# A graph network's second node pass: batch norm's shift as a bias of Exp, and the exponential linear unit in three VectorE operations

## Chip, cores and metric

The kernel runs on one core of one Trainium2 chip. The metric is the device time of one execution in microseconds (us). One core has TensorE (PE: matrix products and transposes through a product with the identity), VectorE (DVE), ScalarE (ACT), GpSimd (POOL), SyncE (SP, which issues DMAs here) and 16 DMA engines.

## What is computed

Four graph layers follow each other, each with a residual and a layer norm. The change lies in the third layer, and in the pass that also carries out the fourth for all nodes. `x` has 50,000 nodes with 128 features; there are 12,500 edges.

```python
def elu(x):
    return jnp.where(x > 0, x, jnp.expm1(x))
def batchnorm_train(x, gamma, beta):
    mean = jnp.mean(x, axis=0)
    var = jnp.mean((x - mean) ** 2, axis=0)
    return gamma * (x - mean) * jax.lax.rsqrt(var + BN_EPS) + beta
# third layer; agg is a mean over incoming edges, zero for nodes without any
z = jnp.concatenate([x, agg], axis=1)
return elu(batchnorm_train(z @ W2 + b2, g2, be2))
# around it
x = _layernorm(x + layer3(x))
x = _layernorm(x + layer4(x))     # layer4: segment_sum(w * x[row]) @ W.T + b
```

## The kernel before

The nodes lie in 56 groups of 7 x 128 rows (`NG` = 56, `G` = 7). The nodes with incoming edges are worked on apart, in 14 groups of edges (`EG` = 14). Every engine has its own program written out by hand; they meet at semaphores. `step` makes a counter, `wait(engine, step, step.done(q))` waits until group q has passed that step, `prev` and `prev2` stand for the groups q-1 and q-2.

The second node pass (functions `p2_...`) treats all 56 groups as if no edge came in. For each group, with two buffers (`u` = 0, 1):

- SP loads the rows x (`p2_load`), four groups ahead, and later stores the result (`p2_store`). During the first 14 groups it also loads two blocks, `Z` and `YS`, for the last stage.
- PE transposes x to columns (`p2_transpose`, L950) into the PSUM buffer `acc` or `pY`; ACT copies it to SBUF (`p2_keep`, L1375).
- PE multiplies it by `w2s`, the weight matrix with batch norm's scale folded in (`p2_product`, L960), into the same PSUM buffer. Batch norm's shift is put there first, by a product of three bf16 rows of the shift (`bias3`, whose sum has nearly fp32's precision) with ones (L957). Features lie on partitions here, nodes along the free dimension.
- ACT computes the exponential (`p2_exp`, L1349).
- DVE computes min(exp, 1) + x (`p2_low`, L1867), then max(z, 0) + that (`p2_high`, L1872). This is x + elu(z) + 1; the 1 falls away when rows are centred.
- PE multiplies by the centring matrix `Cm` and by a column of the last bias (`p2_centre`, L968 and L969), which also turns the columns back to rows, in `pX` or `pZ`. ACT sums squares and takes the root of the variance (`p2_square`, L1358 to L1363). DVE makes the second variance and adds the bias (`p2_var`, L1876; `p2_sum`, L1884). ACT takes the last root (`p2_root`, L1368, L1370), and POOL multiplies by it (`p2_out`, L660).

In the loop the engines are staggered: PE does the product of q+2, the transpose of q+3 and the centring of q+1; ACT the exponential of q+2, the copy of q+3, the root of q, the squares of q+1; DVE low and high of q+1, variance and sum of q. A transpose of q+3 waits for high of q+1, whose buffer it overwrites. Between group 13 and group 14 stands `boundary(3, D)`, a stop in which rows of edge sums that cross tiles are put right.

Ahead of the edge part of the fourth layer, DVE works out batch norm's scale and shift (`bn2c`, two columns), PE spreads the scale over a matrix (L942) and turns the shift into a row (L943), and DVE cuts this row into three bf16 parts (`split`, L1493 to L1497). SP brings them to three partitions through memory (`load_bias`).

Of the kernel before, what the change touches and what calls it, by code (L numbers as in the profile page):

```python
# [38 lines left out]
P = 128  # L39
D = 128  # L40
G = 7
# [61 lines left out]
def build(nc, x, xT, edge_attr_T, dst1, src, weight, W_conv_T, b_conv, W_aggr, b_aggr, W_l1, b_l1,  # L103
          W1, b1, g1, be1, W2, b2, g2, be2, W3_T, b3, out):
    f32, i32, f16, bf16 = mybir.dt.float32, mybir.dt.int32, mybir.dt.float16, mybir.dt.bfloat16
    ALU = mybir.AluOpType
    ACT = mybir.ActivationFunctionType
# [3 lines left out]
    with ctx:  # L111
        def sb(name, shape, dt=f32):
            return ctx.enter_context(nc.sbuf_tensor(name, shape, dt))
# [7 lines left out]
        def dram(name, shape, dt=f32):  # L121
            return nc.dram_tensor(name, shape, dt, kind="Internal").ap()

        def scratch(i):
            return WK[:, i, :].rearrange("p (k f) -> p k f", k=G)


        x2_dram = dram("x2_dram", (NG + 4, P, G * D))
        parts_dram = dram("parts_dram", (3, 3, D), bf16)
        lookup_dram = dram("lookup_dram", (NPAD, 2))  # L130
        table = [dram("sums0", (EPAD, CW))] + [dram(f"sums{n}", (EPAD, D)) for n in (1, 2, 3)]
        xdT_dram, zdT_dram = dram("xdT_dram", (EG, P, G * P)), dram("zdT_dram", (EG, P, G * P))
# [5 lines left out]
        WK = sb("WK", [P, 12, G * D])  # L138
# [11 lines left out]
        bn1c, bn2c = sb("bn1c", [P, 2]), sb("bn2c", [P, 2])  # L150
        S1, S2 = sb("S1", [P, EG]), sb("S2", [P, EG])
        bnw = sb("bnw", [P, 6])
        bias3 = sb("bias3", [3, D], bf16)
        b3parts = sb("b3parts", [3, D], bf16)
        ones3 = sb("ones3", [3, P], bf16)
# [63 lines left out]
        def tiles(t):  # L219
            return t[:, 0:G * D].rearrange("p (k f) -> p k f", k=G)  # L220
# [59 lines left out]
        def edge_steps(*names):  # L280
            out_ = {}
            for k in names:
# [24 lines left out]
        d2_x, d2_p, d2_st = [sem("d2_x0"), sem("d2_x1")], [sem("d2_p0"), sem("d2_p1")], [sem("d2_stored0"), sem("d2_stored1")]  # L307
        gram_sums = sem("gram_sums")
        p2 = {k: step("p2_" + k, 1 if k in ("T", "v", "t", "r7", "s", "o") else 0)
              for k in ("T", "xT", "mm", "exp", "v", "t", "r4", "r7", "sq", "ln", "sd", "w", "lnw", "rho", "s", "o")}  # L310

        p2_x, p2_st = [sem("p2_x0"), sem("p2_x1")], [sem("p2_stored0"), sem("p2_stored1")]
        d3_l = [sem("d3_sums0"), sem("d3_sums1")]
# [6 lines left out]
        def wait(eng, st, value):  # L320
            eng.wait_ge(st.sem if isinstance(st, (Step, Chain)) else st, value)
# [35 lines left out]
        def _(sp):  # L357
# [45 lines left out]
            def load_bias(n, row_parts, to):  # L403

                sp.dma_start(parts_dram[n:n + 1, :, :], row_parts).then_inc(bias_st, 16)
                sp.wait_ge(bias_st, 16 * (n + 1))
                sp.dma_start(to[0:3, :], parts_dram[n, :, :]).then_inc(bias_l, 16)
# [121 lines left out]
            sp.wait_ge(d2_st[0], 16 * EG // 2)  # L529
            sp.wait_ge(d2_st[1], 16 * EG // 2)  # L530
            bn_done2.passed(sp)
            load_bias(2, parts, bias3)
            for u in (0, 1):
                sp.dma_start(WK[:, u, :], x2_dram[u, :, :]).then_inc(p2_x[u], 16)
            with sp.Fori(0, EG // 2) as i:
# [155 lines left out]
        def _(pe):  # L691
# [247 lines left out]
            mm(pY[:, 0:1], w2a[:, :], GM[:, D:D + 1], start=True, stop=True)  # L939
            mm(pY[:, 1:2], GP, ones[:, 0:1], start=True, stop=True).then_inc(gr_q.sem, 1)  # L940
            bn_t[1].passed(pe)
            mm(pX[:, 0:D], ones[:, :], SCD, start=True, stop=True)  # L942
            mm(pY[0:1, 0:D], bn2c[:, 1:2], ident[:, :], start=True, stop=True).then_inc(bn_b[1].sem, 1)  # L943
            bn_done[1].passed(pe)

            def p2_transpose(q, h, u):
# [6 lines left out]
            def p2_product(q, u):  # L953
                wait(pe, p2["xT"], p2["xT"].done(q))
                z = p2_z[u]
                for a, b in ((0, 4), (4, G)):
                    mm(z[:, a * P:b * P].rearrange("f (k n) -> f k n", n=P), bias3[0:3, :],  # L957
                       ones3[0:3, :].unsqueeze(1).broadcast_to([3, b - a, P]), start=True, stop=False, skip_group_check=True)
                for a, b in ((0, 4), (4, G)):
                    last = mm(z[:, a * P:b * P], w2s[:, :], WK[:, 6 + u, a * P:b * P], start=False, stop=True, skip_group_check=True)  # L960
                last.then_inc(p2["mm"].sem, 1)

            def p2_centre(q, u):
# [25 lines left out]

            h_rows(0, 0)  # L990
            each_group(pe, loop_h)
            pe.wait_ge(bias_l, 48)
            p2_transpose(0, 0, 0)
            p2_transpose(1, 0, 1)
            p2_product(0, 0)
# [36 lines left out]
        def _(act):  # L1032
# [313 lines left out]
            def p2_exp(q, u):  # L1346
                wait(act, p2["r7"], p2["r7"].prev2(q))
                wait(act, p2["mm"], p2["mm"].done(q))
                A(scratch(4 + u), tiles(p2_z[u]), ACT.Exp).then_inc(p2["exp"].sem, 1)  # L1349

            def p2_square(q, u):
                wait(act, p2["w"], p2["w"].prev(q))
# [21 lines left out]
                wait(act, p2["T"], p2["T"].prev(q + 1))  # L1374
                A(scratch(6 + u), tiles(p2_z[u]), ACT.Copy).then_inc(p2["xT"].sem, 1)  # L1375

            act.wait_ge(bias_st, 48)
            p2_keep(0, 0)
            p2_keep(1, 1)
            p2_exp(0, 0)  # L1380
# [52 lines left out]
        def _(dve):  # L1433
            chain = [0]

            def link(ins):

                chain[0] += 1
                ins.then_inc(vlink, 1)
                dve.wait_ge(vlink, chain[0])  # L1440
# [50 lines left out]
            def split(row_, to):  # L1491

                link(dve.tensor_copy(to[:, 0, :], row_))  # L1493
                link(tt(rest, row_, to[:, 0, :], ALU.subtract))
                link(dve.tensor_copy(to[:, 1, :], rest))
                link(tt(rest, rest, to[:, 1, :], ALU.subtract))
                link(dve.tensor_copy(to[:, 2, :], rest))  # L1497
# [333 lines left out]
            dve.sem_inc(bn_t[1].sem, 1)  # L1831
            bn_b[1].passed(dve)
            link(tt(w2s[:, :], w2a[:, :], pX[:, 0:D], ALU.mult))
            split(pY[0:1, 0:D], parts)
            dve.sem_inc(bn_done[1].sem, 1)

            def elu_sum(st, q, exp_, high, x_T):
# [26 lines left out]

            def p2_low(q, u):
                wait(dve, p2["exp"], p2["exp"].done(q))
                stt(out=scratch(4 + u), in0=scratch(4 + u), scalar=1.0, in1=scratch(6 + u), op0=ALU.min, op1=ALU.add)\  # L1867
                    .then_inc(p2["v"].sem, 1)

            def p2_high(q, u):  # L1870
                wait(dve, p2["v"], p2["v"].done(q))
                stt(out=scratch(4 + u), in0=tiles(p2_z[u]), scalar=0.0, in1=scratch(4 + u), op0=ALU.max, op1=ALU.add).then_inc(p2["t"].sem, 1)  # L1872

            def p2_var(q, u):
                wait(dve, p2["sd"], p2["sd"].done(q))
# [98 lines left out]
```

## Time and profile before

| | us |
|---|---|
| median of 3 runs | 1961.98 |
| lowest, highest | 1959.83, 1964.37 |
| the profiled execution's own time | 1962.88 |
| its span, first to last instruction | 1961.1 |
| PE busy | 1317.2 |
| DVE busy | 1236.7 |
| ACT busy | 1071.4 |
| POOL busy | 843.0 |

An average over the span says little here, as the stages have different limits. The second node pass runs from about 1445 us of the span to about 1795 us. The rows further down are from it, but for a few that show what a kind of operation takes elsewhere. A matmul's end is modelled in the profile. "idle before" in the groups, and the number in brackets in an order of time, is the time in which that engine stood still before the instruction, with what ended it.

### The profile page before, as it was taken

To read this page: it belongs to the slowest core of one execution; us is meant where nothing else is said; L and a number is where in the kernel's file an instruction comes from. 1 tells how busy PE (TensorE), PEld (TensorE's weight loads), DVE (VectorE), ACT (ScalarE), POOL (GpSimd) and SP (SyncE) were. 2 spreads that over 40 slices of the span, in tenths; PEclk is the share of its full clock that TensorE was granted. 3 is DMA by queue.
4 is the path that set the end of the run, shared out by engine and by line. 5 is a ranking of instruction groups with operands and counts; after the bars stand their busy time and mean duration, and the time that the engine had idled before them with its cause. 6 is when DMAs were issued, how large, how long until landed. Compare 5 with 4: busy or idle time off the path is not lost. (4 is left out here: it accounts for less than half of the span.)

```text
span 1961.1 us, 33612 instructions
## 1 busy us (share of the span) xinstructions
PE 1317.2 (67%) x7732; PEld 1053.5 (54%) x7732; DVE 1236.7 (63%) x4754; ACT 1071.4 (55%) x4475; POOL 843.0 (43%) x856
## 2 busy tenths in 40 slices
PE   3775566766466564677566645676999899998430
PEld 1443455665465553455465544455878687786420
DVE  6664776765566645988588862224647677776760
ACT  1333444665466642554567742225867677777970
POOL 4773673000644405455475515551113233332776
PEclk9986777999677876878888877888999999998565
DMA  3112443444566645656356549983249655554321
GB/s 85 47 47 74 141 141 104 125 131 127 86 113 116 132 102 82 137 123 118 102 164 172 167 140 150 142 152 67 76 143 310 202 152 150 154 156 139 92 80 38
DMA packets 222266, 244.20 MB, mean 125 GB/s; under 512 B 21129, under 2 KB 177942, under 8 KB 222218
## 3 DMA queue, kind: packets, MB, share of 16 engines
q1 hardware_dynamic: 200138, 205.85, 33.7%
q0 software_dynamic: 22080, 37.82, 16.4%
q8 instruction: 16, 0.26, 0.1%
q14 instruction: 32, 0.26, 0.0%
HBM read 145.88 MB, written 98.98 MB: 125 GB/s over the span
## 5 line engine op out<-in xcount | busy, mean ns | idle before, releaser
L592 POOL DMA_INDIRECT GS<-sums,IX x294 | 289.4, 984 | 117.4 <-issue 85.5
L592 POOL DMA_INDIRECT GS<-in_x,IX x196 | 201.5, 1028 | 75.9 <-issue 52.2
L660 POOL TENSOR_TENSOR GS<-WK,pn 128x896 f32<-128x896 f32 x56 | 113.7, 2031 | 237.2 <-ACT pn L1370 237.2
L762 PE MATMUL acc<-XM 128*128 128x129 f32 x784 | 122.0, 317 | 132.6 <-DVE XM L1599 132.6
L762 PEld LDWEIGHTS acc<-XM 128*128 128x128 f32 x784 | 111.0, 225 | 147.2 <-DVE XM L1599 147.2
L1040 ACT ACTIVATE WK<-WK 128x128 f32<-128x128 f32 x490 | 144.1, 295 | 58.1 <-DVE WK L1581 44.3
L1040 ACT ACTIVATE WK<-pX 128x128 f32<-128x128 f32 x350 | 91.2, 292 | 90.5 <-PE pX L756 56.1
L756 PEld LDWEIGHTS pX<-wM,WK 128*128 128x128 f32 x700 | 117.3, 260 | 26.7 <-issue 26.7
L756 PE MATMUL pX<-wM,WK 128*128 128x128 f32 x700 | 129.3, 357 | 0.0
L685 POOL DMA_INDIRECT out<-YS,OUTI x98 | 103.1, 1052 | 50.4 <-issue 28.3
L622 POOL DMA_INDIRECT sums<-LR,REPI x4 | 4.0, 1010 | 267.5 <-issue 173.0
L771 PE MATMUL pY<-WK 128*128 128x128 f32 x392 | 69.9, 350 | 72.8 <-DVE WK L1671 72.8
L1574 DVE RECIPROCAL small<-small 128x7 f32<-128x7 f32 x141 | 27.6, 196 | 138.6 <-ACT small L1053 53.8
L592 POOL DMA_INDIRECT GS<-lookup_dram,IX x98 | 94.7, 966 | 39.5 <-issue 28.1
L771 PEld LDWEIGHTS pY<-WK 128*128 128x128 f32 x392 | 65.3, 259 | 75.2 <-issue 75.2
L697 PE MATMUL pX<-bias,ones 3*128 3x512 bf16 (+1 forms) x128 | 46.3, 452 | 83.1 <-ACT WK L1253 43.4
L1816 DVE TENSOR_SCALAR GS<-GS,RC 128x128 f32<-128x128 f32 x98 | 20.8, 299 | 125.2 <-DMA GS<-sums,IX 125.2
L1581 DVE SCALAR_TENSOR_TENSOR WK<-pX,small,cB 128x128 f32<-128x128 f32 x350 | 95.0, 343 | 1.8
L1040 ACT ACTIVATION_READ_ACCUMULATOR WK<-WK 128x1 f32 x490 | 91.5, 187 | 0.0
L968 PE MATMUL pX<-Cm,WK 128*128 128x128 f32 x406 | 88.9, 310 | 0.0
L968 PE MATMUL pZ<-Cm,WK 128*128 128x128 f32 x392 | 85.9, 310 | 0.0
L1591 DVE TENSOR_SCALAR WK<-WK,small 128x128 f32<-128x128 f32 x392 | 83.4, 294 | 0.2 <-issue 0.2
(362 smaller groups left out, 4053.3 us busy)
## 6 DMA issues: line engine op xcount, KB each, us to landing
WK<-x_dram SPq DMA_DIRECT2D x60, 448.0 KB, 4.0
WK<-in_xT SPq DMA_DIRECT2D x58, 448.0 KB, 5.5
x_dram<-WK SPq DMA_DIRECT2D x56, 448.0 KB, 5.3
out<-GS SPq DMA_DIRECT2D x56, 448.0 KB, 3.2
sums<-PT SPq DMA_DIRECT2D x42, 448.0 KB, 3.0
WK<-sums SPq DMA_DIRECT2D x28, 448.0 KB, 5.3
sums<-PT SPq DMA_DIRECT2D x14, 462.0 KB, 4.2
XM<-sums SPq DMA_DIRECT2D x14, 462.0 KB, 3.8
```

What stands on the lines that cost most here:

```text
L592: pool.indirect_dma_start(GS[:, u, k, 0:width], None, rows_of, bass.IndirectOffsetOnAxis(ap=IX[:, u, k:k + 1], axis=0)).then_inc(gathered[ ...
L660: pool.tensor_tensor(GS[:, u, :, 0:D], scratch(10 + u), pn[:, u, 4, :].unsqueeze(2).broadcast_to([P, G, D]), ALU.mult)\
L685: pool.indirect_dma_start(out, bass.IndirectOffsetOnAxis(ap=OUTI[:, t:t + 1], axis=0), YS[:, t, :], None, bounds_check=NODES - 1, oob_is_e ...
L697: mm(to[:, a * D:b * D].rearrange("p (k f) -> p k f", f=D), ones3[0:3, :], row_parts[0:3, :].unsqueeze(1).broadcast_to([3, b - a, D]), sta ...
L756: last = mm(tiles(to)[:, k, :], WK[:, u, k * P:(k + 1) * P], wM[:, :], start=False, stop=True, skip_group_check=True)
L762: last = mm(acc[:, 0, 0:D + 1], XM[:, k, 0:D], XM[:, k, 0:D + 1], start=False, stop=False, skip_group_check=True)
L771: last = mm(pYt[:, k, :], scratch(M)[:, k, :], scratch(EQF)[:, k, :], start=True, stop=True)
L968: mm(rows_[:, k, :], scratch(4 + u)[:, k, :], Cm[:, :], start=True, stop=True)
L1040: last = A(junk[:, k, 0:D], src_t[:, k, :], ACT.Square, accum_out=ss[:, k:k + 1])
L1574: dve.reciprocal(r, sd).then_inc(st.sem, 1)
L1581: last = stt(out=scratch(2 + u)[:, k, :], in0=tiles(of)[:, k, :], scalar=R1[:, k:k + 1], in1=cB[:, :], op0=ALU.mult, op1=ALU.add)
L1591: last = ts(scratch(4 + u)[:, k, :], scratch(2 + u)[:, k, :], R2[:, k:k + 1], None, ALU.mult)
```

## The change

The shift is no longer put into PSUM. The product alone lies there, z without shift; ACT adds the shift as the exponential's bias, a column. With s the shift, low becomes min(exp(z + s), 1) + s + x, in two DVE operations with a semaphore between them, and high becomes max(z, -s) + that; `low2` is the column -s. The matmuls of the bias, the row of the shift, its cutting into three and its way through memory go.

```diff
@@ sync
             bn_done2.passed(sp)
-            load_bias(2, parts, bias3)
...
@@ tensor
             bn_t[1].passed(pe)
-            mm(pX[:, 0:D], ones[:, :], SCD, start=True, stop=True)
-            mm(pY[0:1, 0:D], bn2c[:, 1:2], ident[:, :], start=True, stop=True).then_inc(bn_b[1].sem, 1)
+            mm(pX[:, 0:D], ones[:, :], SCD, start=True, stop=True).then_inc(bn_b[1].sem, 1)
...
                 for a, b in ((0, 4), (4, G)):
-                    mm(z[:, a * P:b * P].rearrange("f (k n) -> f k n", n=P), bias3[0:3, :],
-                       ones3[0:3, :].unsqueeze(1).broadcast_to([3, b - a, P]), start=True, stop=False, skip_group_check=True)
-                for a, b in ((0, 4), (4, G)):
-                    last = mm(z[:, a * P:b * P], w2s[:, :], WK[:, 6 + u, a * P:b * P], start=False, stop=True, skip_group_check=True)
+                    last = mm(z[:, a * P:b * P], w2s[:, :], WK[:, 6 + u, a * P:b * P], start=True, stop=True)
...
-            pe.wait_ge(bias_l, 48)
@@ scalar
-                A(scratch(4 + u), tiles(p2_z[u]), ACT.Exp).then_inc(p2["exp"].sem, 1)
+                A(scratch(4 + u), tiles(p2_z[u]), ACT.Exp, bias=bn2c[:, 1:2]).then_inc(p2["exp"].sem, 1)
...
-            act.wait_ge(bias_st, 48)
@@ vector
-            split(pY[0:1, 0:D], parts)
+            link(ts(low2, bn2c[:, 1:2], -1.0, None, ALU.mult))
...
             def p2_low(q, u):
                 wait(dve, p2["exp"], p2["exp"].done(q))
-                stt(out=scratch(4 + u), in0=scratch(4 + u), scalar=1.0, in1=scratch(6 + u), op0=ALU.min, op1=ALU.add)\
-                    .then_inc(p2["v"].sem, 1)
+                ts(scratch(4 + u), scratch(4 + u), 1.0, bn2c[:, 1:2], ALU.min, ALU.add).then_inc(p2["c"].sem, 1)
+                wait(dve, p2["c"], p2["c"].done(q))
+                tt(scratch(4 + u), scratch(4 + u), scratch(6 + u), ALU.add).then_inc(p2["v"].sem, 1)
 
             def p2_high(q, u):
                 wait(dve, p2["v"], p2["v"].done(q))
-                stt(out=scratch(4 + u), in0=tiles(p2_z[u]), scalar=0.0, in1=scratch(4 + u), op0=ALU.max, op1=ALU.add).then_inc(p2["t"].sem, 1)
+                stt(out=scratch(4 + u), in0=tiles(p2_z[u]), scalar=low2, in1=scratch(4 + u), op0=ALU.max, op1=ALU.add).then_inc(p2["t"].sem, 1)
```

TensorE's instructions in the pass's loop, product of a group in `pY` and the transposes that follow it (L321 is the helper `wait`), before:

```order
L957 MATMUL pY<-ones,bias 128x512
L957 MATMUL pY<-ones,bias 128x384
L960 MATMUL pY<-WK,w2s 128x512
L960 MATMUL pY<-WK,w2s 128x384
L321 ISA
L950 MATMUL acc<-ident,WK 128x128 x7
```

and now:

```order
L322 REGISTER_ALU
L956 MATMUL pY<-WK,w2s 128x512
L956 MATMUL pY<-WK,w2s 128x384
L322 ISA
L949 MATMUL acc<-ident,WK 128x128 x7
```

Two matmuls in front of the product are gone; line numbers are shifted.

VectorE's instructions in the same loop, for one group: low, high, the variance, the sum. Before:

```order
L1867 SCALAR_TENSOR_TENSOR WK<-WK 128x896
L321 REGISTER_ALU
L1872 SCALAR_TENSOR_TENSOR WK<-pY,WK 128x896
L321 REGISTER_ALU
L1876 TENSOR_SCALAR pn<-pn,kc 128x7
L1877 SCALAR_TENSOR_TENSOR pn<-pX,pn 128x7
```

and now:

```order
L1861 TENSOR_SCALAR WK<-WK,bn2c 128x896
L1863 TENSOR_TENSOR WK<-WK 128x896
L322 REGISTER_ALU
L1867 SCALAR_TENSOR_TENSOR WK<-pY,low,WK 128x896
L322 REGISTER_ALU
L1871 TENSOR_SCALAR pn<-pn,kc 128x7
L1872 SCALAR_TENSOR_TENSOR pn<-pX,pn 128x7
```

One more operation of 128x896 stands in front of high, and with it in front of the variance of the group before.

## Rows read from the trace of the kernel before

**Rows 1.** Stretches: us, busy of PE, PEld, DVE, ACT, POOL, clock, DMA share, GB/s.
```profile
1500.00:1520.00 20.00, 20.00 (x144) 16.46 (x143) 15.34 (x40) 15.35 (x70) 7.29 (x4) 1.00 0.93 308
...
1400.00:1440.00 40.00, 35.72 (x283) 31.37 (x282) 21.50 (x25) 31.35 (x119) 6.56 (x7) 1.00 0.23 69
1553.00:1790.00 237.00, 237.00 (x1630) 190.25 (x1630) 175.75 (x479) 181.40 (x791) 80.36 (x40) 1.00 0.51 155
```

**Rows 2.** Waits from 1560 to 1780: total us, times, the longest.
```profile
DVE pn L1876 <- ACT pn L1363: 54.5, 37, 1.5
...
ACT WK L1349 <- PE acc L960: 13.7, 19, 0.7
```

**Rows 3.** One group in order of time: start us, us, engine, line, operation.
```profile
1641.94 0.55 PE L957 MATMUL acc<-ones,bias 3*128 3x512 bf16 x2
...
1642.42 1.77 PE L960 MATMUL acc<-WK,w2s 128*128 128x512 f32 x4
...
1643.54 0.29 DVE L1876 TENSOR_SCALAR pn<-pn,kc 128x7 f32<-128x7 f32 x1 [1.47 <-ACT pn L1363]
...
1644.03 0.93 PE L950 MATMUL pY<-ident,WK 128*128 128x128 f32 x7
...
1644.23 0.92 ACT L1349 ACTIVATE WK<-acc 128x896 f32<-128x896 f32 x1 [0.72 <-PE acc L960]
...
1645.82 1.08 DVE L1867 SCALAR_TENSOR_TENSOR WK<-WK 128x896 f32<-128x896 f32 x1
...
1646.37 2.08 POOL L660 TENSOR_TENSOR GS<-WK,pn 128x896 f32<-128x896 f32 x1 [3.88 <-ACT pn L1370]
...
1646.94 1.09 DVE L1872 SCALAR_TENSOR_TENSOR WK<-acc,WK 128x896 f32<-128x896 f32 x1
...
1647.91 0.55 PE L957 MATMUL pY<-ones,bias 3*128 3x512 bf16 x2
...
1649.51 0.29 DVE L1876 TENSOR_SCALAR pn<-pn,kc 128x7 f32<-128x7 f32 x1 [1.47 <-ACT pn L1363]
```

**Rows 4.** The bias matmuls of one buffer: ns min/median/max, first and last start.
```profile
L957 PE MATMUL acc<-ones,bias x58: 321/384/598, 1445.2 to 1785.3; 3*128 3x512 bf16 x29, 3*128 3x384 bf16 x29
```

**Rows 5.** Groups, whole span: shapes and count, then busy us, mean ns, idle before.
```profile
L1843 DVE TENSOR_TENSOR WK<-WK 128x896 f32<-128x896 f32 x21 | 22.9, 1093 | 2.3
...
L1753 DVE TENSOR_SCALAR WK<-WK 128x896 f32<-128x896 f32 x14 | 8.7, 620 | 3.5 <-ACT WK L1224 3.5
...
L1562 DVE TENSOR_SCALAR WK<-WK,sc 128x392 f32<-128x392 f32 x1 | 0.4, 424 | 0.0
...
L1563 DVE TENSOR_SCALAR MASK<-WK 128x392 f32<-128x392 f32 x1 | 0.4, 365 | 0.0
...
L1361 ACT ACTIVATE pn<-pn,eps_ln 128x7 f32<-128x7 f32 x57 | 17.2, 302 | 1.8
...
L1368 ACT ACTIVATE pn<-pn 128x7 f32<-128x7 f32 x56 | 11.8, 211 | 0.0
```

**Rows 6.** The start of the pass, in order of time.
```profile
1449.60 1.09 DVE L1872 SCALAR_TENSOR_TENSOR WK<-acc,WK 128x896 f32<-128x896 f32 x1
...
1450.84 0.95 PE L950 MATMUL acc<-ident,WK 128*128 128x128 f32 x7 [1.23 <-DVE WK L1872]
```

**Rows 7.** Behind the stop after group 13, in order of time.
```profile
1543.96 0.92 PE L957 MATMUL acc<-ones,bias 3*128 3x512 bf16 x2 [0.56 <-DVE LR L1613]
...
1544.81 3.35 PE L960 MATMUL acc<-WK,w2s 128*128 128x512 f32 x4
```

**Rows 8.** The end of batch norm's scale and shift, in order of time.
```profile
1344.10 0.15 DVE L1727 TENSOR_SCALAR bnw<-bnw 128x1 f32<-128x1 f32 x1
...
1347.33 0.38 PE L943 MATMUL pY<-ident,bn2c 128*1 128x128 f32 x2
...
1348.07 0.28 DVE L1493 CAST parts<-pY 1x128 bf16<-1x128 f32 x1
...
1349.55 1.28 ACT L1317 ACT_TABLE_LOAD   x1 [4.24 <-DVEq L1835]
```

More of the change, by code:

```diff
@@ L128, in build @@
         x2_dram = dram("x2_dram", (NG + 4, P, G * D))
-        parts_dram = dram("parts_dram", (3, 3, D), bf16)
+        parts_dram = dram("parts_dram", (2, 3, D), bf16)
         lookup_dram = dram("lookup_dram", (NPAD, 2))
@@ L152, in build @@
         bnw = sb("bnw", [P, 6])
+        low2 = sb("low2", [P, 1])[:, :]
         bias3 = sb("bias3", [3, D], bf16)
@@ L309, in build @@
         p2 = {k: step("p2_" + k, 1 if k in ("T", "v", "t", "r7", "s", "o") else 0)
-              for k in ("T", "xT", "mm", "exp", "v", "t", "r4", "r7", "sq", "ln", "sd", "w", "lnw", "rho", "s", "o")}
+              for k in ("T", "xT", "mm", "exp", "c", "v", "t", "r4", "r7", "sq", "ln", "sd", "w", "lnw", "rho", "s", "o")}
         p2_x, p2_st = [sem("p2_x0"), sem("p2_x1")], [sem("p2_stored0"), sem("p2_stored1")]
```

## Prediction

> **What bounds the kernel now.** I read the busy time by stretch first. In the second node pass TensorE is busy for all of 1553 to 1790 us, 237.00 of 237.00, at the full clock (1.00, that is 2.4 GHz), while VectorE is busy 175.75 and ScalarE 181.40 [rows 1]. A matmul's end is modelled, so I checked this with the waits of that pass: VectorE waits 1.5 us in each group, for the statistic that ScalarE makes (54.5 us in 37 waits), and ScalarE waits 0.7 us in each for the product on TensorE [rows 2]. TensorE has no wait among the longest. So TensorE sets the pace and the other two have slack. Then I read one group in order of time [rows 3]. The same row, TensorE's bias matmuls, comes at 1641.94 and at 1647.91: a group takes 5.97 us.
>
> How the groups hang together, since this decides the result. The pass handles 56 groups with two buffers. For group q TensorE computes the product of q+2, transposes q+3, and centres q+1. VectorE does low (L1867) and high (L1872) of q+1, then variance and sum of q. The transpose of q+3 overwrites the PSUM buffer that high of q+1 reads, so it waits for that high.
>
> **What it removes on TensorE.** From the start of the bias matmuls to the start of the product is 1642.42 - 1641.94 = 0.48 us [rows 3]. There is no wait in that stretch, and it lies on the engine that sets the pace, so all of it should come off a group: 5.97 - 0.48 = 5.49 us. No work hides it. The pass has 58 products (29 in each buffer, the first at 1445.2, the last in acc at 1785.3) [rows 4].
>
> **What it adds on VectorE.** Low becomes two operations. (a) A tensor_scalar of 128x896 with both scalars immediate takes 0.62 us (L1753). Here one scalar is a column of SBUF; of two operations on 128x392 the one with a column took 424 ns, the one without 365 ns, so I add 0.06: 0.68 us [rows 5]. No row shows the wide one with a column. Its lower end is 0.62; the upper is that of an operation that runs as slowly as the old fused one, 1.08 [rows 3] plus 0.06, so 1.15 us. I take 0.68, from the same shape and engine. (b) The wait for the first before the second: high starts 1.12 us after low, whose own time is 1.08, so 0.04 us [rows 3]. (c) The second, a tensor_tensor of 128x896, takes 1.09 us (L1843) [rows 5] against 1.08 for the fused one: 0.01. (d) High gets its limit from a column in place of a constant: 0 to 0.06, I take 0.06. Sum 0.68 + 0.04 + 0.01 + 0.06 = 0.79 us a group, bounds 0.67 and 1.26.
>
> VectorE works from 1643.54 to 1646.94 + 1.09 = 1648.03, 4.49 us, and then idles until 1649.51 [rows 3]. With the change it works 4.49 + 0.79 = 5.28 us, still under 5.49. The idle time covers it, with 0.2 us left.
>
> The Trainium skill, "VectorE: DVE Perf Modes", section "Rules for kernel authors", speaks against this edit: it advises to minimise the count of operations, since each is drained whether chained or not. The trace agrees that an operation has a fixed price: from 392 to 896 elements L1563 and L1753 grow by 255 ns, 0.51 ns an element, which leaves 0.17 us that does not depend on size [rows 5]. By that rule alone the pass would get slower by 0.79 us a group, 44 us in all; by the waits of rows 2 it is covered.
>
> **What comes next on the path.** The tightest new place is TensorE's transposes, which wait for high. At the start of the pass, where they do wait, high ends at 1449.60 + 1.09 = 1450.69 and they start at 1450.84, 0.15 us later [rows 6]. In steady state high ends at 1648.03 and they start at 1644.03 + 5.97 = 1650.00, so 1.82 us are spare [rows 3]. Between a statistic of ScalarE (1643.54) and those transposes two products pass, so the transposes come 2 x 0.48 earlier after it, and high comes 0.79 later: 1.82 - 0.96 - 0.79 = 0.07 us remain. The same as a loop over two groups: VectorE 5.28, then 0.15, then from the transposes to the next statistic of that buffer 1649.51 - 1644.03 = 5.48 [rows 3], together 10.91, or 5.46 a group. TensorE alone gives 5.49. The two are equal within my error, so I take 5.50: a gain of 0.465.
>
> **Edits elsewhere.** ScalarE's Exp gets a bias column: Ln with one took 302 ns, without 211, so +0.09 us [rows 5]. ScalarE has 0.7 us of waiting ahead of the Exp, of which 0.48 goes, and the Exp's result is not needed until VectorE has ended its sum (Exp from 1644.23 for 0.92, low from 1645.82) [rows 3]. I cost it at nothing; without that cover it would be 5 us.
>
> Before the edge part starts, the shift's row was made by a matmul (from 1347.33) and cut into three by five VectorE operations (1348.07 until ScalarE starts at 1349.55) [rows 8]. ScalarE waits for this, and everything after it. The matmul frees about 0.35 of its 0.38 us, the five operations 1.48, and one operation on a column (0.15 us as L1727 [rows 8], with gap and signal 0.27) comes in: a gain of 0.35 + 1.48 - 0.27 = 1.56 us. The bias's round trip through memory on the DMA queue runs beside other work: 0.
>
> At the start of the pass the first product starts 0.48 earlier, but its Exp, low and high are on the path to the first transpose that waits (ScalarE's 0.09 and VectorE's 0.79): a loss of 0.40 us.
>
> **DMA in the first 14 groups.** Here each group also loads two blocks for the last stage, and the DMA engines are 0.93 busy at 5.97 us a group [rows 1]. The bytes of a group do not change, so the floor is 0.93 x 5.97 = 5.55 us: I take a gain of 0.42 there. After group 13 stands a stop, in which TensorE waits for boundary rows from memory. Behind it a product takes 3.35 us against 1.77 [rows 3, 7], so the clock is at its lower level (1.2 GHz); there the bias matmuls take 0.85 us (1543.96 to 1544.81) [rows 7], which goes. Fuller DMA queues may lengthen the stop a little: I put 0.3 us.
>
> **Sum.** 14 groups x 0.42 = 5.9; one at the low clock 0.85; 41 groups x 0.465 = 19.1; batch norm 1.56; start -0.40; stop -0.3. Together 26.7 us. The profiled execution took 1962.88 us, its span 1961.1, so it would be 1936.2; it lies 0.9 above the median of 1961.98. From the median: 1961.98 - 26.7 = 1935.3. I say 1935.5.
>
> **Rivals.**
> A. As above, 1932 to 1940. Chance 0.62.
> B. VectorE's chain takes over. If the tensor_scalar is as slow as the fused operation, 1.15 in place of 0.68, VectorE needs 5.28 + 0.47 = 5.75 us a group and sets the pace; the loop gives (5.75 + 0.15 + 5.48)/2 = 5.69. The gain is then 0.22 in 55 groups, 12 us, plus 1.7 elsewhere: 1948. Against it: L1753 has the same shape. For it: GpSimd's large operation (L660, from 1646.37 for 2.08 us) begins 0.55 us after low does [rows 3], so the end of the tensor_scalar and the addition behind it lie beside it. The Trainium skill, "GPSIMD Engine Reference", says that GpSimd shares its SBUF interfaces with VectorE and that they contend when VectorE uses two ports; this would be its price here. Half the effect gives 1941. Chance 0.18.
> C. The DMA engines fill up in the first 14 groups, and loads of x come late: a group stays at 5.75 there and the stop grows by 2 us. This loses 14 x 0.2 + 2 = 5 us: 1940.5. For it: 0.93. Chance 0.10.
> D. Slower. TensorE now waits a moment for high in each group, and its clock falls to the lower level. A product takes 3.35 us there against 1.77 [rows 3, 7], 1.58 more; the transposes and the centring would add to that. At 1.58 or more a group, 17 of the 55 groups at the low clock cancel the gain; if all are, the pass loses 55 x 1.58 = 87 - 27 = 60 us: 2022, and with 22 groups 1970. Against it: the window 1400 to 1440 shows the clock at 1.00 with TensorE idle for 4.3 of 40 us [rows 1], and after a wait of 1.23 us the transposes still took 0.95 us [rows 6]. The Trainium skill, "TensorE: Matmul & The Clock Gate", section "A second HAM failure mode: psum-queue depth-cycling", tells of short idle times between groups of matmuls that make the clock swing; no wait in this pass shows that. Chance 0.04.
> E. The bias matmuls are not on the path, and only batch norm's 1.56 us is gained: 1960.5. Rows 2 speak against it. Chance 0.06.
>
> VectorE alone can't make it slower: that needs more than the 1.47 us that it idles now, and the upper bound is 1.26.
>
> **Numbers.** A, B and C are faster by over 0.2% (3.9 us, about what a measurement of this kernel can tell from no change): 0.90. E is the same: 0.06. D is slower: 0.04. The range takes in A, B and C with their bounds: 1930 (if also 0.05 more goes per group) to 1948.
>
> **What would show it.** The same row of TensorE's product should come every 5.45 to 5.56 us; VectorE's wait for the statistic should shrink from 1.47 to about 0.2; the tensor_scalar should take about 680 ns; ScalarE's Exp 1.01 us; a small wait of TensorE's transposes for high may show. The clock must stay at 1.00. A group near 5.7 with VectorE never idle is B; TensorE waiting for a load of x is C; a gain of under 5 us is E.

## The result, and the profile after

| | before | after |
|---|---|---|
| median, us | 1960.9 of 4 runs | 1998.38 of 4 runs |
| lowest, highest | 1956.97, 1964.37 | 1986.86, 2003.71 |
| span of the profiled execution | 1961.1 | 2002.0 |
| one group in the steady part | 5.966 | 6.546 |
| pass, product of group 0 to product of group 57 | 345.91 | 379.56 |

The kernel became slower: the ratio of after to before is 1.0184, with a 95% interval of 1.0132 to 1.0235. The prediction was 1935.5 us, 1.3% faster.

Where the time went can be read from the starts of TensorE's products. The pass is 33.65 us longer: 2.96 from product 0 to product 2 (9.57 before, 12.53 after), 7.83 in the 13 groups up to the stop, 0.46 at the stop and behind it, and 22.40 in the 40 groups from there. Batch norm gives 1.55 back. The rest of the 40.9 us between the two spans, 8.8 us, lies in the main ahead of batch norm (its VectorE copy starts at 1341.59 before and at 1350.43 after), where the two programs are alike. That stretch differs from one execution to the next: in three of the kernels below, run on one chip and also alike there, the same copy starts at 1340.12, 1341.50 and 1349.24. So it is not put down to the change.

The page's chain of work that ended last, of after (shares of the span by engine, then by line):

```profile
DVE 16%; issue 7%; POOL 6%; PE 5%; ACT 4%; DMA 3%; DVEq 0%; POOLq 0%; ACTq 0%; SPq 0%
DVE WK L1863 6%; DVE WK L1879 5%; POOL out L685 3%; DMA GS<-sums,IX 3%; POOL GS L592 2%; ACT WK L1318 2%; DVE WK L1861 2%; PE pZ L917 1%; PE pZ L782 1%; DVE pn L1871 1%; PE pY L978 1%; DVE WK L1867 1%; PE acc L956 0%; DVE WK L1847 0%; PE pZ L1017 0%
```

Before, PE held 21% of that chain and DVE 2%. Now VectorE leads it, and the line with the largest share is L1863, the addition that was to cost 0.01 us more than the fused operation.

The stretches that answer to [rows 1], of after (us, busy of PE, PEld, DVE, ACT, POOL, clock, DMA share, GB/s):

```profile
1500.00:1520.00 20.00, 16.90 (x119) 13.74 (x120) 19.66 (x42) 14.62 (x61) 5.68 (x3) 1.00 0.85 279
1553.00:1820.00 267.00, 226.20 (x1561) 182.98 (x1558) 254.06 (x519) 189.45 (x799) 78.00 (x41) 0.98 0.46 140
```

The roles are exchanged. TensorE was busy for all of its stretch; now it idles for 41 of 267 us, and VectorE is busy for 254 of them (an operation that has begun and is held up counts as busy). The DMA share from 1500 to 1520 fell from 0.93 to 0.85, so memory is not what holds the groups up. The waits from 1560 to 1780, which answer to [rows 2] (total us, times, the longest):

```profile
PE pY L949 <- DVE WK L1867: 15.7, 16, 1.3
ACT WK L1370 <- PE pY L949: 14.9, 17, 1.2
PE acc L949 <- DVE WK L1867: 14.3, 15, 1.0
...
DVE pn L1871 <- ACT pn L1358: 2.0, 1, 2.0
```

VectorE's wait for the statistic, 54.5 us in 37 waits before, is down to a single one. TensorE's transposes (L949) now wait about 1 us for high (L1867) in nearly every group. One group in order of time, which answers to [rows 3] (L1861 and L1863 are low's two operations, L1867 is high, L660 GpSimd's multiplication, L1344 the exponential, L1370 the copy, L1363 and L1365 the root):

```profile
1639.90 0.68 DVE L1861 TENSOR_SCALAR WK<-WK,bn2c 128x896 f32<-128x896 f32 x1
...
1640.25 1.87 POOL L660 TENSOR_TENSOR GS<-WK,pn 128x896 f32<-128x896 f32 x1 [4.67 <-ACT pn L1365]
...
1640.62 2.46 DVE L1863 TENSOR_TENSOR WK<-WK 128x896 f32<-128x896 f32 x1
...
1643.11 1.15 DVE L1867 SCALAR_TENSOR_TENSOR WK<-pY,low,WK 128x896 f32<-128x896 f32 x1
...
1643.51 1.01 ACT L1344 ACTIVATE WK<-acc,bn2c 128x896 f32<-128x896 f32 x1 [0.18 <-PE acc L956]
...
1644.40 0.95 PE L949 MATMUL pY<-ident,WK 128*128 128x128 f32 x7 [0.96 <-DVE WK L1867]
...
1645.40 0.92 ACT L1370 ACTIVATE WK<-pY 128x896 f32<-128x896 f32 x1 [0.88 <-PE pY L949]
...
1646.44 0.21 ACT L1365 ACTIVATE pn<-pn 128x7 f32<-128x7 f32 x1
1646.45 0.68 DVE L1861 TENSOR_SCALAR WK<-WK,bn2c 128x896 f32<-128x896 f32 x1
...
1646.73 1.94 POOL L660 TENSOR_TENSOR GS<-WK,pn 128x896 f32<-128x896 f32 x1 [4.60 <-ACT pn L1365]
...
1647.16 2.45 DVE L1863 TENSOR_TENSOR WK<-WK 128x896 f32<-128x896 f32 x1
```

The tensor_scalar takes 0.68 us, high 1.15, the exponential 1.01, all as forecast. The addition takes 2.46 in place of 1.09. It begins while GpSimd's operation runs, and it ends 0.96 us after that has ended: 1640.25 + 1.87 = 1642.12, and 1640.62 + 2.46 = 1643.08. The same holds for all 47 additions of the pass that began behind GpSimd's operation: each ended 0.94 to 0.95 us after it. So this was the theory to be tested: **an addition with both inputs in SBUF makes nearly no progress while GpSimd's operation runs.** In the start of the pass, where GpSimd has nothing to do yet, the same line of the same kernel takes 1.09:

```profile
1455.51 1.09 DVE L1863 TENSOR_TENSOR WK<-WK 128x896 f32<-128x896 f32 x1
```

The trace of before has the other side of it, which the prediction looked at and did not read. There the old, fused low also had two SBUF inputs, but it began 0.55 us ahead of GpSimd's operation [rows 3]. Low took its usual 1.08, and it was GpSimd that was long. Two GpSimd rows of before, the first in a normal group, the second at the stop with VectorE idle beside it:

```profile
1530.75 2.08 POOL L660 TENSOR_TENSOR GS<-WK,pn 128x896 f32<-128x896 f32 x1 [3.88 <-ACT pn L1370]
...
1536.79 1.69 POOL L660 TENSOR_TENSOR GS<-WK,pn 128x896 f32<-128x896 f32 x1 [3.96 <-ACT pn L1370]
```

Whichever of the two comes first goes through, and the other waits. Before, VectorE came first, and GpSimd's 0.4 us cost nobody anything. In after, low has two parts. GpSimd starts during the first one, is itself held a little by it (1.87 us with 0.33 of the tensor_scalar left, 1.94 with 0.40 left, against 1.69), and goes on ahead of the addition; VectorE waits.

This closes a loop of one group: high ends at 1644.26, transposes 0.14 later, ScalarE's copy 1.00 after their start, GpSimd 1.33 after the copy's start (the copy stands ahead of the root in ScalarE's order, and GpSimd waits for the root), 1.94 for GpSimd, 0.94 until the addition is over, 0.04 and 1.15 for high. The sum is 6.54, and the group takes 6.55. Since GpSimd's start hangs on high of one group before, the loop keeps the two operations on top of each other.

### The profile page after: what moved, and what is told of

It reads as the page before. It is cut to its first block and busy times, and to the rows that moved or that the text cites. A ratio compares the mean times of both kernels' runs of the same rounds, so it can differ in the third digit from the quotient of the medians.

```text
span 2002.0 us, 33427 instructions
## 1 busy us (share of the span) xinstructions
PE 1304.5 (65%) x7614; PEld 1046.6 (52%) x7614; DVE 1344.4 (67%) x4807; ACT 1082.7 (54%) x4475; POOL 832.5 (42%) x856
## 5 line engine op out<-in xcount | busy, mean ns | idle before, releaser
L660 POOL TENSOR_TENSOR GS<-WK,pn 128x896 f32<-128x896 f32 x56 | 106.6, 1903 | 277.4 <-ACT pn L1365 269.3
L1863 DVE TENSOR_TENSOR WK<-WK 128x896 f32<-128x896 f32 x57 | 133.1, 2335 | 2.0
```

The lines of the kernel that those rows point to most:

```text
L660: pool.tensor_tensor(GS[:, u, :, 0:D], scratch(10 + u), pn[:, u, 4, :].unsqueeze(2).broadcast_to([P, G, D]), ALU.mult)\
L1863: tt(scratch(4 + u), scratch(4 + u), scratch(6 + u), ALU.add).then_inc(p2["v"].sem, 1)
```

## Experiments

Each time stands beside that of the kernel before on the same chip. Where no range or ratio is given, the time is that of a single execution. Four executions of after spread over 17 us, so these kernels are read by the time of one group, from the starts of TensorE's products, and by rows; small differences between their totals say nothing.

**The addition's kind.** Addition written as another opcode, against after:

```diff
-                tt(scratch(4 + u), scratch(4 + u), scratch(6 + u), ALU.add).then_inc(p2["v"].sem, 1)
+                stt(out=scratch(4 + u), in0=scratch(4 + u), scalar=1.0, in1=scratch(6 + u), op0=ALU.mult, op1=ALU.add).then_inc(p2["v"].sem, 1)
```

> The changed kernel with the addition written as scalar_tensor_tensor (x1, then add): the same two tensors, another operation. Theory H: it is held as well, 2.4 to 2.5 us, 2000 us. Rival R in the form that tensor_tensor is slow here as an operation: 1.1 us and about 1936 us.

Measured: 1993.91 us (before 1959.78), group 6.547. From 1560 to 1760 (shapes and count, busy us, mean ns, idle before):

```profile
L1863 DVE SCALAR_TENSOR_TENSOR WK<-WK 128x896 f32<-128x896 f32 x30 | 73.6, 2455 | 1.0
```

This is the opcode of the old low, and it takes 2.46 us where that took 1.08. So the choice of a tensor_tensor is not the cause.

**The split alone.** Before, with its bias matmuls, and low in two operations with constants (with a step `c` for the wait between them):

```diff
...
-                stt(out=scratch(4 + u), in0=scratch(4 + u), scalar=1.0, in1=scratch(6 + u), op0=ALU.min, op1=ALU.add)\
-                    .then_inc(p2["v"].sem, 1)
+                ts(scratch(4 + u), scratch(4 + u), 1.0, 0.0, ALU.min, ALU.add).then_inc(p2["c"].sem, 1)
+                wait(dve, p2["c"], p2["c"].done(q))
+                tt(scratch(4 + u), scratch(4 + u), scratch(6 + u), ALU.add).then_inc(p2["v"].sem, 1)
```

> The kernel before with low split in two and nothing else: the bias matmuls stay, min and add 0.0 in the first operation. Theory H: the gap between the two lets GpSimd in, the addition takes 2.4 to 2.5 us. The group is then set by the loop high, transposes (1.00 to the copy), copy, root (1.33 to GpSimd), GpSimd 1.9, the rest of the addition 0.94, high 1.13: about 6.45 us, 1988 us (1980 to 1995). If the split costs only its own time (0.62 + 0.04 us, the prediction's pricing), VectorE's idle time covers it: 5.97 us a group and 1961 us.

Measured: 1988.98 us (before 1959.78), group 6.424, the addition 2459 ns from 1560 to 1760. The split alone makes before slower by 29 us in this execution, and by 0.46 us a group (6.424 against 5.966). Neither the shift as ScalarE's bias nor the column as VectorE's limit is needed for it. In order of time:

```profile
1635.33 0.62 DVE L1867 TENSOR_SCALAR WK<-WK 128x896 f32<-128x896 f32 x1
...
1635.61 1.88 POOL L660 TENSOR_TENSOR GS<-WK,pn 128x896 f32<-128x896 f32 x1 [4.54 <-ACT pn L1370]
...
1635.98 2.45 DVE L1869 TENSOR_TENSOR WK<-WK 128x896 f32<-128x896 f32 x1
```

**Everything but the split.** After with the fused low (the shift is left out of the sum, so that this is after's TensorE and ScalarE with before's low):

```diff
-                ts(scratch(4 + u), scratch(4 + u), 1.0, bn2c[:, 1:2], ALU.min, ALU.add).then_inc(p2["c"].sem, 1)
-                wait(dve, p2["c"], p2["c"].done(q))
-                tt(scratch(4 + u), scratch(4 + u), scratch(6 + u), ALU.add).then_inc(p2["v"].sem, 1)
+                stt(out=scratch(4 + u), in0=scratch(4 + u), scalar=1.0, in1=scratch(6 + u), op0=ALU.min, op1=ALU.add)\
+                    .then_inc(p2["v"].sem, 1)
```

> The changed kernel with low in one fused operation again, as in the kernel before: min(exp, 1) + x. The shift is left out of that sum, so the output lacks it. Theory H (hold): a VectorE operation with two tensors from SBUF and a large GpSimd operation exclude each other, and whichever starts first goes first. Here the fused operation starts 0.5 us ahead of GpSimd's again, takes 1.08 us, GpSimd's takes 2.0 to 2.1; nothing else is slower, and TensorE sets the pace: a group every 5.49 us, 1935 us (1930 to 1940). Rival N (the bias matmuls were worth nothing, the group is bound by something else): 5.9 us a group, 1955 to 1960. Rival R (the changed kernel's addition is slow by itself) says nothing against 1935 here.

Measured: 1936.16 us (1923.65 to 1936.95) against 1959.78, ratio 0.9853, interval 0.9812 to 0.9894; group 5.397. Stretches, and one group:

```profile
1475.00:1520.00 45.00, 44.23 (x313) 36.51 (x312) 36.08 (x98) 37.77 (x162) 18.65 (x8) 1.00 0.99 331
1560.00:1760.00 200.00, 200.00 (x1448) 170.71 (x1447) 166.18 (x445) 172.50 (x743) 90.09 (x38) 1.00 0.56 170
```

```profile
1645.97 1.08 DVE L1861 SCALAR_TENSOR_TENSOR WK<-WK 128x896 f32<-128x896 f32 x1
...
1646.21 2.38 POOL L660 TENSOR_TENSOR GS<-WK,pn 128x896 f32<-128x896 f32 x1 [3.01 <-DVE WK L1878]
```

Low came first by 0.24 us and took 1.08; GpSimd took 2.38 where it takes 1.69 alone; I had expected a lead of 0.5 us and 2.0 to 2.1 us. TensorE is busy throughout again, 200.00 of 200.00, and no wait of it for another engine shows there, so 5.397 is its own floor, and the bias matmuls were worth 5.966 - 5.397 = 0.57 us a group. In groups 3 to 15 a group took 5.56 at a DMA share of 0.99.

**A shorter GpSimd operation.** After, with L660 on 4 or on 1 of the 7 tiles (the other tiles of the result are not written). With 4:

```diff
-                pool.tensor_tensor(GS[:, u, :, 0:D], scratch(10 + u), pn[:, u, 4, :].unsqueeze(2).broadcast_to([P, G, D]), ALU.mult)\
+                pool.tensor_tensor(GS[:, u, 0:4, 0:D], scratch(10 + u)[:, 0:4, :], pn[:, u, 4, 0:4].unsqueeze(2).broadcast_to([P, 4, D]), ALU.mult)\
```

> The changed kernel with GpSimd's operation over 4 of the 7 tiles (the other three are left out, so their rows of the output are not made). Theory H (exclusion): the addition starts to work when GpSimd ends and needs 0.94 us from there, whatever GpSimd's length. GpSimd alone takes 1.68 us for 7 tiles, so about 1.05 for 4; it begins 0.35 us after the tensor_scalar and gets 0.3 of waiting, so the addition takes 1.8 to 1.9 us, the group 5.95, the time about 1963 (1957 to 1970). Rival (the two share bandwidth and both slow down by a factor): the addition's end keeps no fixed distance to GpSimd's end.

> As the kernel with 4 tiles, but GpSimd works on 1 of 7. Theory H: GpSimd ends shortly after the addition's start, which then takes 1.1 to 1.4 us; VectorE sets the pace at 5.5 us a group; 1940 us (1934 to 1946). Rival R (slow by itself): 2.4 us and 2000.

Measured: 1956.61 us with 4 tiles and 1931.89 with 1 (before 1954.5); groups 5.905 and 5.504. Both times lie under the ranges that I had given; the kernel before took 5 us less on this chip than on the first. The addition's mean behind the stop fell from 2386 ns to 1812 and 1170. With 4 tiles:

```profile
1641.89 1.30 POOL L660 TENSOR_TENSOR GS<-WK,pn 128x512 f32<-128x512 f32 x1 [4.60 <-ACT pn L1365]
...
1642.33 1.81 DVE L1863 TENSOR_TENSOR WK<-WK 128x896 f32<-128x896 f32 x1
```

and with 1:

```profile
1643.57 0.77 POOL L660 TENSOR_TENSOR GS<-WK,pn 128x128 f32<-128x128 f32 x1 [4.82 <-DVE WK L1879]
...
1644.12 1.17 DVE L1863 TENSOR_TENSOR WK<-WK 128x896 f32<-128x896 f32 x1
```

Whatever GpSimd's size, the addition ends 0.95 us after GpSimd's end: 1644.14 against 1643.19, and 1645.29 against 1644.34. VectorE's own operation is the same in all three, and it is held for as long as GpSimd has left. If both were slowed by a factor, the distance would not stay the same. That is the most direct proof here.

**GpSimd out of the way.** The complete after, with GpSimd's multiplication of q held back until VectorE has made the variance of q+1, so that it lies beside the sum (the last group ahead of the stop and the last of all aren't held back). Since its store comes later too, SP issues the load of q+4 ahead of the store of q-1. The first 14 groups are changed in the same way:

```diff
-            def p2_out(q, h, u):
+            def p2_out(q, h, u, behind=True):
+                if behind:
+                    wait(pool, p2["w"], p2["w"].done(q + 1))
...
-                    r = i * 2 + (EG + u)
-                    p2_load(r + 4, u)
-                    p2_store(r, u)
+                    p2_load(i * 2 + (EG + u + 4), u)
+                    p2_store(i * 2 + (EG - 1 + u), 1 - u)
```

> The changed kernel, complete, with GpSimd's operation for group q held back until the variance of group q+1 is done on VectorE, and each group's store put behind the next group's loads on SP's queue. Theory H: GpSimd now runs beside VectorE's sum, which reads one tensor from PSUM and does not exclude it. The addition takes 1.09 us, GpSimd's operation 1.7, the group 5.5 us; 1936 us (1932 to 1942), faster than both. Rival R (the addition is slow by itself, for its place or its form): the addition stays at 2.46 us and the time at 2000. Rival S (the later store delays a load of x): 5.7 to 6.0 us a group, with TensorE waiting for a load.

Measured: 1941.98 us (1931.47 to 1948.7) against 1959.78, ratio 0.9886, interval 0.9849 to 0.9924. The whole change is in it, and it is faster than before. Stretches, and one group:

```profile
1500.00:1520.00 20.00, 19.98 (x150) 17.13 (x149) 18.87 (x52) 16.94 (x71) 6.75 (x4) 1.00 1.00 335
1560.00:1760.00 200.00, 199.76 (x1421) 166.00 (x1421) 189.36 (x471) 170.15 (x731) 61.11 (x37) 1.00 0.55 166
```

```profile
1639.04 1.15 DVE L1877 SCALAR_TENSOR_TENSOR WK<-pY,low,WK 128x896 f32<-128x896 f32 x1
...
1640.34 0.96 PE L959 MATMUL pY<-ident,WK 128*128 128x128 f32 x7
...
1640.88 1.69 POOL L666 TENSOR_TENSOR GS<-WK,pn 128x896 f32<-128x896 f32 x1 [3.48 <-DVE pn L1884]
...
1642.53 0.68 DVE L1871 TENSOR_SCALAR WK<-WK,bn2c 128x896 f32<-128x896 f32 x1
...
1643.24 1.09 DVE L1873 TENSOR_TENSOR WK<-WK 128x896 f32<-128x896 f32 x1
...
1644.18 1.75 PE L966 MATMUL pY<-WK,w2s 128*128 128x512 f32 x4
...
1645.85 0.29 DVE L1881 TENSOR_SCALAR pn<-pn,kc 128x7 f32<-128x7 f32 x1 [0.33 <-ACT pn L1368]
```

GpSimd ends at 1642.57, ahead of the addition: 1.69 and 1.09, both their time alone. The group takes 5.50, the prediction's figure, and VectorE's wait for the statistic is 0.33 in every second group.

**The same with SP's old order** (the store of q ahead of the load of the next group):

> The changed kernel, complete, with GpSimd held back until the variance of the next group, but SP's queue in its old order: the store of group q in front of the load of x for group q+5. By the rows of the kernel with both edits, GpSimd ends 1.7 us after the variance and the store is issued 0.2 us later, the load 0.8 us behind it, and lands 4 us later: about 1.3 us after the transposes want it. So TensorE waits for the load, and the group is 5.8 to 6.2 us, 1955 to 1975 us. If the load is not late, 1942 as with the new order.

Measured: 1998.57 us (before 1954.5). The addition is at 1092 ns and GpSimd at 1686, as they should be, yet the group takes 6.55. The waits from 1560 to 1760:

```profile
DVE pn L1876 <- ACT pn L1363: 39.9, 29, 5.5
PEld pY L954 <- DMA WK<-x_dram: 23.8, 15, 2.7
```

TensorE waits for x. SP's program is one queue: the store waits for the later GpSimd, and the load stands behind it. I had put this at 1955 to 1975 us and 5.8 to 6.2 us a group. The mechanism was right, and its size was about twice what I thought: 1.05 us a group over the 5.50, where I had 0.3 to 0.7. By itself the run proves nothing about the addition; it shows what moving one step costs if the queue behind it isn't moved too.

**GpSimd held for a shorter time.** As the held-back version with the load first, but GpSimd waits only for the addition of q+2 (the lines against that version):

```diff
-                    wait(pool, p2["w"], p2["w"].done(q + 1))
+                    wait(pool, p2["v"], p2["v"].done(q + 2))
```

> The changed kernel, complete, with SP's new order, and GpSimd held back only until the addition of group q+2 is done (in place of the next variance). Theory H: the addition takes 1.09 us, but GpSimd's 1.7 us now lie on high and on the three small operations of the variance, two of which have two SBUF tensors or a two-port form; one of them waits until GpSimd ends, 0.3 to 0.8 us. Group 5.5 to 6.0 us, 1940 to 1965. If small operations are not held, 5.5 us and 1940.

Measured: 1940.07 us (before 1954.5), group 5.783.

```profile
1641.72 1.15 DVE L1877 SCALAR_TENSOR_TENSOR WK<-acc,low,WK 128x896 f32<-128x896 f32 x1
...
1642.01 1.68 POOL L666 TENSOR_TENSOR GS<-WK,pn 128x896 f32<-128x896 f32 x1 [4.15 <-DVE WK L1873]
...
1642.80 0.93 DVE L1881 TENSOR_SCALAR pn<-pn,kc 128x7 f32<-128x7 f32 x1
```

Two things are to be seen. High, which reads PSUM and one tensor of SBUF, runs beside GpSimd and neither is longer (1.15 and 1.68). The small tensor_scalar with 7 columns, behind it, takes 0.93 in place of 0.29: it ends at 1643.73, 0.04 after GpSimd's end at 1643.69, and so it goes in 53 groups, 0.62 to 0.93 us long. So the wait isn't a matter of how much VectorE reads, and a tensor_scalar is subject to it too.

**The clock at the start and behind the stop.** The held-back version twice, side by side in five rounds: as it is, and with discarded matmuls ahead of the two waits:

```diff
+            for _ in range(3):
+                mm(pX[:, 0:512], ident[:, :], WK[:, 6, 0:512], start=True, stop=True)
             wait(pe, p2["t"], p2["t"].done(0))
...
+            for _ in range(5):
+                mm(acc[:, 0, :], ident[:, :], WK[:, 6, 0:512], start=True, stop=True)
             boundary(3, D)
```

> The kernel with GpSimd held back and SP's new order once more, beside the one with added matmuls, on the same chip: a ratio of 0.989 to the kernel before, and the lower clock behind both waits.

> The complete kernel with GpSimd held back and SP's new order, and besides matmuls of 128x512 whose result is thrown away: three at the start of the pass, where TensorE waits 2.8 us for the first high, and five at the stop after group 13, where it waits 4.5 us for boundary rows. Theory C (clock): in the kernels without the bias matmuls the clock falls to its lower level after these waits; the product that follows takes 3.33 us against 1.75, and product 0 to product 2 takes 13 us against 9.6 before. With TensorE busy the product behind each wait takes 1.8 us, the start takes 10 us, the interval behind the stop 5.6 to 6 us against 7.5; 4 to 6 us less than without, about 1936 us. If the clock is not the cause, the start stays at 13 us and the time at 1942, or more by what the added matmuls overrun.

Measured: 1928.48 us (1924.89 to 1936.0) as it is, ratio 0.9869, interval 0.9846 to 0.9892; 1921.55 (1917.65 to 1927.56) with the matmuls, ratio 0.9826, interval 0.9803 to 0.9848; before 1955.47. Behind the stop, as it is, and then with the matmuls:

```profile
1527.85 3.35 PE L966 MATMUL acc<-WK,w2s 128*128 128x512 f32 x4 [0.56 <-DVE LR L1617]
```

```profile
1529.54 1.77 PE L966 MATMUL acc<-WK,w2s 128*128 128x512 f32 x4 [0.56 <-DVE LR L1621]
```

The product runs at the full clock behind them, and from product 16 to 17 it takes 6.66 us in place of 7.97: 1.3 us. At the start of the pass the two profiled executions were alike (with the matmuls 9.81, without them 9.89 from product 0 to 2), since this time neither lost the clock, though I had expected it of the version without. So only the stop's part is shown; it makes 1.3 of the 6.9 us between the medians, and the rest stays open. What the matmuls at the start are worth, this pair doesn't show. The profiled executions of the two have the same span (1925.1 and 1925.5), and the intervals touch. The version with the matmuls has the lowest median of all here, 1.7% under before.

## Why the prediction was wrong

**The step that failed** is (c) of what VectorE gets: "the second, a tensor_tensor of 128x896, takes 1.09 us (L1843) against 1.08 for the fused one: 0.01". It took 2.46. The price was right for the operation, and wrong for its place. L1843 runs in other stages, where GpSimd does no arithmetic of this size and at most issues DMAs beside it; here a GpSimd operation of 1.87 us had started just ahead. The bounds failed with it: the upper end of 1.26 took in only a slow tensor_scalar, and VectorE's real surcharge was 0.68 + 0.04 + 1.38 + 0.06 = 2.16. So "VectorE alone can't make it slower" was false: 2.16 is beyond the 1.47 us from which, by the prediction's own words, VectorE decides. The prediction gave "slower" a chance of 0.04, and all of that to the clock.

**Rival B** had the neighbour. It named L660, gave its start and length, and saw that the addition would lie beside it; then it put the price on the tensor_scalar and capped it at 0.47, the difference to the fused operation. The tensor_scalar took its 0.68. The cost is not a surcharge on the operation, it is what is left of GpSimd's, and that was there to be read: GpSimd's 2.08 beside VectorE against 1.69 alone. The order decides who pays, and the split changed the order.

The Trainium skill, "GPSIMD Engine Reference", section "1. Specifications", says that GpSimd shares its SBUF interfaces with VectorE and that they contend when VectorE runs in a two-port mode or has two inputs in SBUF. The trace agrees on the second condition: the addition has two SBUF inputs and took 2.46, and high, with one SBUF tensor and PSUM, was free. For the first, no run here shows in which mode an operation ran; a tensor_scalar of 7 columns took 0.93 in place of 0.29 behind GpSimd. The prediction took up the first condition and overlooked the second, which was the one that mattered.

**What held.** Once GpSimd is out of the way, the prediction's sum comes out nearly whole. A group takes 5.50, as predicted, in part by luck (below). Batch norm gained 1.55 us where 1.56 was predicted; its copy and ScalarE's start, which answers to [rows 8], in after:

```profile
1350.43 0.29 DVE L1815 COPY WK<-acc 128x129 f32<-128x129 f32 x1 [2.44 <-ACT WK L1304]
...
1356.84 1.28 ACT L1312 ACT_TABLE_LOAD   x1 [2.68 <-DVEq L1829]
```

That is 6.41 us, against 7.96 before, and ScalarE's wait went from 4.24 to 2.68. The size is borne out, its second decimal is luck: the same stretch takes 6.40 to 6.42 in seven of the ten profiled executions without the row of the shift and 7.58 to 7.74 in the other three, and 9.36 in the split alone, which has before's program there. The held-back version lies 27.0 us under before in its second series (1955.47 to 1928.48); the prediction's sum was 26.7. In the first series it was 17.8. Of the 9.2 us between the two, the start of the pass explains up to 5.0: from product 0 to 3 the profiled executions took 20.26 us in the first series, with the lower clock, and 15.28 in the second. The rest is open.

**What was mis-sized.** The bias matmuls were worth 0.57 us a group and not 0.48, by the floor of 5.397. The starts of two rows gave 0.48; the rate of the groups gives the true figure. So the prediction's 5.50 was right by the other of its two paths. It took TensorE's own 5.49 and the loop over two groups, 5.46, as equal. TensorE's was 5.397, and the loop sets the pace: in the rows of the held-back version, 0.15 us from the end of high at 1640.19 to the transposes at 1640.34, 5.51 from there to the statistic's use at 1645.85, and 5.34 of VectorE's work to the end of the next high of that buffer at 1651.19. That is 11.00 for two groups, where 10.91 was predicted. The DMA floor of 5.55 in the first groups is a little high: the held-back version ran there at 5.50, at a share of 1.00, and the fused one at 5.56. The store and the load in SP's queue weren't in the sum at all, and needed no place there; the cure that moves GpSimd needs them.

**The start.** I took -0.40 us, by the longer path to the first transposes. Where the clock stayed up, that was right: 9.89 against 9.57, 0.32 us, in the second series of the held-back version. After lost 2.96. TensorE waits 2.78 us for high there, against 1.23 before [rows 6], and in that execution the next product took 3.33 us at a granted clock of 0.50, the lower level:

```profile
1457.94 0.96 PE L949 MATMUL acc<-ident,WK 128*128 128x128 f32 x7 [2.78 <-DVE WK L1867]
...
1464.51 3.33 PE L956 MATMUL acc<-WK,w2s 128*128 128x512 f32 x4
```

But the same wait of 2.78 us at the same place, in the second series of the held-back version, left the clock at 1.00:

```profile
1441.98 0.95 PE L959 MATMUL acc<-ident,WK 128*128 128x128 f32 x7 [2.78 <-DVE WK L1877]
...
1445.82 1.75 PE L966 MATMUL acc<-WK,w2s 128*128 128x512 f32 x4
```

So the loss of about 3 us comes in some executions and not in others: of the profiled ones without bias matmuls, product 0 to 2 took 12.4 to 13.4 us in six (after among them) and 9.8 to 9.9 in four (one of them with the discarded matmuls). What decides it wasn't found. Rival D, a clock that falls in every group, did not come: 0.98 in the stretch of after in which TensorE waited in each group.

## What to carry to other kernels

Before you split one VectorE operation in two, look at what GpSimd starts in that time: in this kernel an operation with two SBUF tensors, and a tensor_scalar too, that began behind GpSimd's start lasted until GpSimd was done, however cheap it was elsewhere. In a trace, compare the shortest and the longest time of each engine's operation of the same shape; where GpSimd's vary (1.69 to 2.08 here), it may be waiting for VectorE, and the order can turn over. If it has turned, move GpSimd's work beside operations that read PSUM and at most one tensor of SBUF (the sum and high here; a tensor_scalar reads only one SBUF tensor and was held all the same), and move what waits for it in SP's queue behind the loads.

## What the runs showed of the hardware

- A VectorE operation with two SBUF tensors and a GpSimd operation that reads SBUF don't share a slower rate, they exclude each other but for 0.14 us. From four kernels: GpSimd's end against the addition's end is 1642.12 and 1643.08 (after), 1637.49 and 1638.43 (the split alone), 1643.19 and 1644.14 (4 tiles), 1644.34 and 1645.29 (1 tile): 0.94 to 0.96 each time, for an operation that takes 1.09 alone, and 0.94 to 0.95 in all the 47 to 53 groups of each pass in which the addition began second.
- It goes both ways, at the same price: what is left of the other's operation, less 0.14. GpSimd takes 1.69 alone, 2.08 with 0.53 us of the fused low left (0.39 more), 2.38 with 0.84 left (0.69 more). The addition pays 1.37 with 1.50 of GpSimd left, and 0.72 with 0.86 left (4 tiles). The wide tensor_scalar holds GpSimd in the same way: 1.94 with 0.40 left (0.25 more).
- The size of VectorE's operation is no protection: a tensor_scalar of 7 columns took 0.93 us in place of 0.29.
- Reading PSUM and one tensor of SBUF is: high ran beside GpSimd in 1.15 us, its time alone, and GpSimd in 1.68.
- One step more in front of a store in SP's queue cost a group 1.05 us (6.55 against 5.50) while the addition and GpSimd's operation took 1.09 and 1.69 us, their time alone.
- After a wait of 2.78 us at the same place, TensorE's granted clock fell to 0.50 in one execution (after) and stayed at 1.00 in another (the held-back version).
